# Audio tower with routed experts, one core: three tables of tiles instead of two, late results added into two planes, half of the sum of the planes placed between the tiles

## The chip, the core and the metric

One Trainium2 chip, one of its cores. The metric is the device time of one execution in microseconds, as the median of several runs. The profile is one execution more, taken by the hardware profiler.

## The reference, cut to what matters

The input has 64 sequences of 125 steps. A windowed linear layer with ReLU and a norm gives `h` with 64 x 121 = 7744 rows ("tokens") of 128 numbers. An attention layer follows, and then a layer of 16 experts with routing:

```python
h = _L0_tok_ref(x, W, b, gamma, beta)                  # conv over 5 steps, relu, batch norm
h = h + _L0_attn_ref(_layernorm(h), Wq, bq, ...)       # 8 heads, residual inside as well
h = h + _L0_ffn_ref(_layernorm(h), Wr, br, Wgate, bgate, W1, W3, W2)

# _L0_ffn_ref: top-2 groups of 4, in each the top-2 experts of 4, each cut by top-p 0.9
tw = _routing_weights(xf, Wr, br, Wgate, bgate)        # (7744, 16), up to 4 weights not zero
for e in range(16):
    out = out + tw[:, e:e+1] * ((silu(xf @ W1[e]) * (xf @ W3[e])) @ W2[e])
```

A token has between one and four experts, and the result of each is added to its row.

## The kernel before, in words

Everything is in one function, `audio_tower`, with one block of instructions for each engine; semaphores order the work. It has three stages.

**Stage 1, the conv** (lines 806 to 815 on PE). Beside it the expert weights are split into two float32r halves each and stored to `halves_w`.

**Stage 2, the attention in steps.** The function `steps` (L401) runs `step(n, ...)` for n = -6 to 72 and `route(g, v)` with n = 17 + 8g + v, up to n = 73. One step handles one sequence of 121 tokens, with the pieces of several neighbouring sequences in flight. On DVE a step (L1124 to L1214) has some twenty small instructions: L1144 adds the bias to the 20 routing logits of one sequence; L1185 and L1187 make `shift1` and `rstd1` from the mean and the inverse deviation of one sequence; L1190 and L1195 are the two layer norms (`xn` from PSUM, `xn2` from SBUF), as `tensor_scalar` with two per-partition scalars. The inverse deviations come from POOL (L743), two sequences at a time. After each 8 sequences a group is complete: `route_part` 0 to 7 (L1243 to L1341) computes the routing of the group on DVE, spread over the steps by `parts_of` (L105: parts in v = 0 to 4 and part 0 of the next group in v = 7). `to_rows` (L1343) writes the slots. POOL then scatters the rows of that group to the DRAM tensor `routed` with indirect DMAs (L770, 32 for a group, 4 in a step, `scatters_by` L134), so that each expert's rows lie together in its own region. The last group (7) is routed behind the steps; part 3 of it ends with L1302, and right behind it comes `x_rest(0, 0)` (L1448), the first DVE instruction of tile 0.

**The tables.** A tile is 512 rows of one expert. Which expert and which rows tile t has is worked out on the chip. Table 1 (`early_tiles` L1394, run at group index 5, v = 5; spread by a matmul at v = 6, read and finished at v = 7) takes 12 whole tiles from the rows of the first 6 groups. Table 2 (`late_tiles` L1404, run inside tile 0 and finished in tile 1) takes all the rest. This execution has 37 tiles.

**Stage 3, the tiles.** The function `tiles` (L435) gives the order on every engine: tiles 0 to 11, a wait for table 2, tiles 12 to 15, and then rounds of four tiles in nested loops with an `If` for each round, and a remainder. In a tile (PE L953, ACT L1081, DVE L1482) the rows are transposed (L934), and for each of 4 chunks c there are a gate and an up product (L920 to L922, 3 matmuls each, since every operand is in two halves), `silu` on ACT (L1086), the product `hid` on DVE (L1488), its halves (L1067 on ACT, L1453 on DVE) and the down product. Gate and up have two PSUM banks each: chunk c needs that `hid` of chunk c-2 is done (L962). The result is transposed back, weighted on DVE (L1477) and scattered by POOL with four indirect DMAs (`add_rows` L783, L788) to the DRAM tensor `planes`. It has four planes of 7744 rows: pick k of a token is written, plainly, to plane k. Planes 1 to 3 are filled with zeros during stage 2 (12 stores of 968 KB, L563). POOL starts with `add_rows` only when all 256 scatters have been issued; the first 12 tiles have result buffers of their own, later ones share four (`result_at` L486, wait in L1464).

SP's queue (L500 on) loads everything. In stage 3 it first issues the weights of tile 0 (L588), waits for the scatters of 6 groups (L589), loads the rows of tile 0, and then weights and rows of tiles 1 to 3; then come 16 stores of padding rows, 328 KB each (L594 to L599), then the loads of tile 4 and on, each when the tile four before it is done.

**The end** (L621 to L633 on SP, L1514 to L1520 on DVE). When every result has landed, 16 parts of 968 KB (4 planes x 4 parts) are loaded through a ring of 8 buffers, DVE adds each to the attention result that was loaded at tile 15 (128 x 1936 for a part), and each finished part is stored. The order of part i is column part c = i // 4, plane k = i % 4:

```python
for i in range(PARTS * PICKED):
    here = resid_flat[:, i // PICKED, :]
    dve.wait_ge(plane_in[i % SUM_RING], 16 * (i // SUM_RING + 1))
    if i % PICKED:
        dve.wait_ge(summed, i)
    nc.vector.tensor_tensor(here, here, plane_part[i % SUM_RING], ALU.add).then_inc(summed, 1)
```

## Time and profile before

| | |
|---|---|
| Median of 3 runs | 940.53 us (939.9 to 941.44) |
| The profiled execution's own time | 940.12 us |
| Its span, first to last instruction | 938.3 us |
| Busy: PE, DVE, ACT, POOL | 733.1, 743.4, 584.4, 540.2 us |
| Mean granted TensorE clock | 0.916 |
| Moved by DMA | 195.67 MB, mean 209 GB/s |

The span is counted from the first to the last instruction; the 1.8 us that the execution's own time has more lie around it. PE is the matmul engine, DVE the vector engine, ACT the scalar engine, POOL the general one, SP the one that issues DMAs ("SPq" is its queue). L12 is line 12 of the kernel before. In a timeline, the bracket at the end of a line is how long the engine sat idle ahead of the instruction and what released it; instructions of DVE overlap slightly, so the distance between two starts is what one costs in the queue, and the second number is its own duration.

### The profile page before, as it was taken

The page shows a single profiled execution, that of the slowest core. Times are in us where ns is not written, and L with a number is a line of the kernel's source. Part 1 is how long each engine was busy: PE and PEld are TensorE (multiplying, and loading weights), DVE is VectorE, ACT ScalarE, POOL GpSimd, SP SyncE. Part 2 cuts the span into 40 slices and gives each one's busy share as a digit, 9 for nine tenths or more (in the row PEclk, how much of TensorE's full clock was granted, in tenths as well). Part 3 has the DMA queues.
Part 4 walks back from the last instruction along what each step waited for, and adds up shares of the span by engine and source line. Part 5 has one row for each costly group of instructions (what it writes and reads, how often), then busy time and mean ns, then how long its engine had stood idle before and what let it go on. Part 6 is the DMA issues. An engine that isn't in the chain of part 4 may idle for free.

```text
span 938.3 us, 17531 instructions
## 1 busy us (share of the span) xinstructions
PE 733.1 (78%) x4700; PEld 548.7 (58%) x4700; DVE 743.4 (79%) x2151; ACT 584.4 (62%) x1500; POOL 540.2 (58%) x609
## 2 busy tenths in 40 slices
PE   6957888878786878787631799999999999998200
PEld 2315666656665666565521678888788888876200
DVE  0458998999999999999783688888788888886295
ACT  1437999979797989798511356666666666664100
POOL 2057655127777767787777777887445454544400
PEclk9978999999899999999855899999999999999655
DMA  8888764448332323232346997768766766663299
GB/s 217 345 328 316 261 208 185 171 148 282 102 89 63 84 56 87 61 99 65 82 113 235 372 325 253 281 231 355 298 249 213 256 217 247 231 232 107 87 424 366
DMA packets 59448, 195.67 MB, mean 209 GB/s; under 512 B 13236, under 2 KB 30189, under 8 KB 52333
## 3 DMA queue, kind: packets, MB, share of 16 engines
q1 hardware_dynamic: 42268, 164.34, 48.9%
q0 software_dynamic: 17104, 30.44, 10.6%
q8 instruction: 34, 0.56, 0.2%
q14 instruction: 42, 0.34, 0.1%
HBM read 109.73 MB, written 80.98 MB: 203 GB/s over the span
## 4 chain that ended last, share of the span: by engine, by line
PE 40%; POOL 17%; DVE 14%; issue 10%; DMA 8%; ACT 6%; SPq 3%; DVEq 0%; POOLq 0%; ACTq 0%
POOL routed L770 14%; DMA resid<-planes 4%; PE scores_ps L920 3%; PE scores_ps L921 3%; PE scores_ps L922 3%; PE pt_ps L921 3%; PE pt_ps L922 3%; PE pt_ps L920 3%; DVE row_low L1177 3%; PE proj_ps L813 2%; ACT probs L1021 2%; PE dve_ps L813 2%; PE act_ps L934 2%; PE dve_ps L950 2%; PE o_ps L922 2%
## 5 line engine op out<-in xcount | busy, mean ns | idle before, releaser
L770 POOL DMA_INDIRECT routed<-rows_all,slots x256 | 265.2, 1036 | 81.8 <-issue 81.8
L788 POOL DMA_INDIRECT planes<-resid,out_ids x148 | 155.2, 1049 | 39.5 <-issue 35.1
L1067 ACT ACTIVATE hid_hi<-resid 128x512 fp32r<-128x512 f32 x148 | 93.7, 633 | 109.1 <-DVE resid L1488 109.1
L1021 ACT ACTIVATE probs<-scores_ps,row_low 121x121 f32<-121x121 f32 x512 | 137.5, 408 | 2.1 <-DVE row_low L1177 1.8
L1488 DVE TENSOR_TENSOR resid<-resid,pt_ps 128x512 f32<-128x512 f32 x148 | 101.7, 687 | 42.0 <-PE pt_ps L922 32.8
L1453 DVE TENSOR_TENSOR hid_lo<-resid,hid_hi 128x512 fp32r<-128x512 f32 x148 | 102.7, 694 | 20.6 <-ACT hid_hi L1067 17.0
L1086 ACT ACTIVATE resid<-scores_ps 128x512 f32<-128x512 f32 x148 | 88.5, 598 | 36.7 <-PE scores_ps L922 35.0
L1050 ACT ACTIVATE v_heads<-act_ps,bv_heads,head_mask 128x121 f32<-128x121 f32 x256 | 101.4, 568 | 0.0
L841 PE MATMUL scores_ps<-v_heads,q_cm 64*121 64x484 f32 x256 | 70.1, 619 | 25.8 <-ACT probs L1021 24.4
L1177 DVE TENSOR_REDUCE row_low<-scores_ps 121x8 f32<-121x968 f32 x64 | 74.1, 1157 | 3.2 <-PE scores_ps L841 2.6
L866 PE MATMUL pt_ps<-ident,probs 121*121 121x121 f32 x512 | 75.0, 292 | 0.0
L1029 ACT ACTIVATE probs_t<-pt_ps 121x484 f32<-121x484 f32 x128 | 71.5, 660 | 1.5 <-PE pt_ps L866 1.5
L858 PE MATMUL o_ps<-probs_t,v_tok 121*32 121x121 f32 x1024 | 40.1, 273 | 41.1 <-DVE att L1170 41.1
L866 PEld LDWEIGHTS pt_ps<-ident,probs 121*121 121x121 f32 x512 | 62.7, 195 | 12.0 <-issue 12.0
L920 PE MATMUL scores_ps<-x_hi,w_slot 128*128 128x512 f32 x148 | 65.8, 445 | 4.6 <-issue 2.8
L754 POOL TENSOR_TENSOR marker<-eps_t 128x1 f32<-128x1 f32 x37 | 8.9, 240 | 93.6 <-DVE resid L1477 93.3
L921 PE MATMUL scores_ps<-x_lo,w_slot 128*128 128x512 f32 x148 | 59.5, 402 | 0.0
L922 PE MATMUL scores_ps<-x_hi,w_slot 128*128 128x512 f32 x148 | 59.2, 400 | 0.0
L921 PE MATMUL pt_ps<-x_lo,w_slot 128*128 128x512 f32 x148 | 59.0, 399 | 0.0
L922 PE MATMUL pt_ps<-x_hi,w_slot 128*128 128x512 f32 x148 | 58.8, 397 | 0.0
L920 PE MATMUL pt_ps<-x_hi,w_slot 128*128 128x512 f32 x148 | 58.5, 395 | 0.0
L858 PEld LDWEIGHTS o_ps<-probs_t,v_tok 121*32 121x32 f32 x1024 | 24.4, 109 | 51.9 <-issue 46.2
(220 smaller groups left out, 1904.9 us busy)
## 6 DMA issues: line engine op xcount, KB each, us to landing
w_slot<-halves_w SPq DMA_DIRECT2D x38, 1536.0 KB, 7.3
halves_w<-w_slot SPq DMA_DIRECT2D x14, 1536.0 KB, 6.0
rows_all<-routed SPq DMA_DIRECT2D x38, 328.0 KB, 7.0
planes<-zeros SPq DMA_DIRECT2D x12, 968.0 KB
w_raw<-expert_w SPq DMA_DIRECT2D x11, 768.0 KB, 8.4
conv_in<-planes SPq DMA_DIRECT2D x8, 968.0 KB, 13.8
resid<-planes SPq DMA_DIRECT2D x8, 968.0 KB, 19.1
routed<-pad_rows SPq DMA_DIRECT2D x16, 328.0 KB, 10.3
```

What stands on the lines that cost most here:

```text
L770: pool.indirect_dma_start(out=routed, out_offset=bass.IndirectOffsetOnAxis(ap=slots[:, g, i:i + 1], axis=0), in_=rows[:, g * R + i % R, :] ...
L788: pool.indirect_dma_start(out=planes, out_offset=bass.IndirectOffsetOnAxis(ap=out_ids[:, at, s:s + 1], axis=0), in_=y_rows[:, at, s, :], i ...
L866: mm = pe.transpose(pt_ps[0:SEQ, h // 4, (h % 4) * SEQ:(h % 4 + 1) * SEQ], probs[:, (u - 1) % 2, h, :], ident[0:SEQ, 0:SEQ])
L920: pe.matmul(ps, w_h, x_h, start=start, stop=False)
L921: pe.matmul(ps, w_h, x_l, start=False, stop=False)
L922: return pe.matmul(ps, w_l, x_h, start=False, stop=stop)
L1021: ex = nc.scalar.activation(probs[:, u % 2, h, :], scores_ps[0:SEQ, h // 4, (h % 4) * SEQ:(h % 4 + 1) * SEQ], ACT.Exp, bias=row_low[:, u % ...
L1050: cp = nc.scalar.activation(v_heads[:, u % 2, h, :], vT_ps, ACT.Identity, bias=bv_heads[:, h:h + 1], scale=head_mask[:, h:h + 1])
L1067: nc.scalar.activation(hid_hi[:, c, :], hid[:, c % 2, :], ACT.Copy).then_inc(hid_hi_done, 1)
L1177: nc.vector.tensor_reduce(row_low[:, p, :].rearrange("p (a h) -> p a h", a=2), scores_ps[0:SEQ, :, 0:4 * SEQ].rearrange("p a (h j) -> p a ...
L1453: nc.vector.tensor_tensor(hid_lo[:, c, :], hid[:, c % 2, :], hid_hi[:, c, :].bitcast(F32), ALU.subtract).then_inc(hid_ready, 1)
L1488: nc.vector.tensor_tensor(hid[:, c % 2, :], silu[:, c % 2, :], up_ps[c % 2], ALU.mult).then_inc(hid_done, 1)
```

## The change

- Constants: table 1 and table 2 are now both early and have 6 tiles each; table 1 comes from the rows of 5 groups (at group index 4), table 2 from those of 6 groups (index 5), and the rest is table 3. `early_tiles` and `late_tiles` become one function, `tiles_of(k)`, which keeps in `early_done` how many tiles each expert has given so far.
- SP loads the weights of tiles 0 and 1 within the attention steps (group index 6, v = 1), and the rows of tiles 0 and 1 when the scatters of 5 groups have landed. Before the loads of tile 6 it waits for those of group 6. The 16 padding stores are written four at a time ahead of the loads of tiles 8 to 11.
- Results of tiles 0 to 13 are written plainly to four planes, as before; those of tile 14 and later are added by the indirect DMA (`compute_op`) to plane t % 2. Before the adds of tile 16 and later POOL waits until those of the tile two before have landed. All four planes are now filled with zeros (16 stores).
- `tiles` has four rounds of four tiles (16 to 31) written out, each in an `If`, before the loops. Behind each round DVE sums planes 2 and 3 of one column part (`sum_mid`), loaded by SP (`load_mid`) into two buffers. SP and POOL first wait that the plain results of tiles 0 to 13 have landed. At the end only planes 0 and 1 are loaded and summed, 8 parts.
- In the attention steps on DVE: the logits of 4 sequences are read at once, `shift1` and `rstd1` are made for 2 sequences at once, and `xn` and `xn2` are `scalar_tensor_tensor` with the inverse deviation broadcast as a second tensor.

The core of the diff:

```diff
-EARLY_GROUPS = 6
-EARLY_TILES = 12
+TABLE_GROUPS = (5, 6)
+TABLE_TILES = 6
+EARLY_TABLES = len(TABLE_GROUPS)
+EARLY_TILES = EARLY_TABLES * TABLE_TILES
+MID_ROUNDS = 4
+LOOP_TILES = SURE_TILES + MID_ROUNDS * ROWS
+PLAIN_TILES = SURE_TILES - 2
-ZEROED = (PICKED - 1) * PARTS
-SUM_RING = 8
+ZEROED = PICKED * PARTS
+ADDED_PLANES = 2
+SUM_RING = ADDED_PLANES * PARTS
+MID_RING = 2
...
+            if before_rounds is not None:
+                before_rounds()
+            for r in range(MID_ROUNDS):
+                with eng.If(SURE_TILES + r * ROWS < rounds_end):
+                    for u in range(ROWS):
+                        tile(SURE_TILES + r * ROWS + u, u)
+                if between is not None:
+                    between(r)
             with eng.Fori(0, ROUND_BLOCKS) as k:
-                with eng.If(k * (BLOCK * ROWS) + SURE_TILES < rounds_end):
+                with eng.If(k * (BLOCK * ROWS) + LOOP_TILES < rounds_end):
...
+        def plain_landed(eng):
+
+            eng.wait_ge(added_early, (EARLY_TILES - ROWS) * 16 * SUB)
+            for k in range(ROWS):
+                eng.wait_ge(added[k], len([t for t in range(PLAIN_TILES) if result_at(t, t % ROWS) == k]) * 16 * SUB)
...
+                    load_weights(0, 0)
+                    load_weights(1, 1)
             steps(sp, step, route, unrolled=True)
-            load_weights(0, 0)
-            sp.wait_ge(scattered[0], 16 * SCATTERS * EARLY_GROUPS + 16)
+            sp.wait_ge(scattered[0], 16 * SCATTERS * TABLE_GROUPS[0] + 16)
             load_rows(0, 0)
-            for t in range(1, ROWS):
+            load_rows(1, 1)
+            for t in range(2, ROWS):
...
+                if is_tile_no(t, TABLE_TILES):
+                    sp.wait_ge(table_ready, 2)
+                    sp.wait_ge(scattered[1], 16 * SCATTERS * (TABLE_GROUPS[1] - TABLE_GROUPS[0]))
+                if isinstance(t, int) and EARLY_TILES - PAD_STEPS <= t < EARLY_TILES:
+                    write_pads((t - EARLY_TILES + PAD_STEPS) * (EXPERTS // PAD_STEPS), EXPERTS // PAD_STEPS)
...
+            def load_mid(r):
+                if r == 0:
+                    plain_landed(sp)
+                for k in range(ADDED_PLANES, PICKED):
+                    i = r * (PICKED - ADDED_PLANES) + k - ADDED_PLANES
+                    if i >= MID_RING:
+                        sp.wait_ge(summed, i - MID_RING + 1)
+                    sp.dma_start(mid_part[i % MID_RING], plane_flat[k][:, r, :]).then_inc(plane_in[i % MID_RING], 16)
...
             def add_rows(t, u):
                 pool.wait_ge(y_rows_ready, t + 1)
+                if since(t, PLAIN_TILES + 2):
+                    pool.wait_ge(added[(u - 2) % ROWS], added_before(t - 2, u - 2) + 16 * SUB)
...
+                    if plain:
+                        pool.indirect_dma_start(out=planes, out_offset=to, in_=y_rows[:, at, s, :], in_offset=None).then_inc(landed, 16)
+                    else:
+                        pool.indirect_dma_start(out=planes, out_offset=to, in_=y_rows[:, at, s, :], in_offset=None,
+                                                compute_op=ALU.add).then_inc(landed, 16)
...
-                if has3:
-                    nc.vector.tensor_tensor(logits[:, (u - 9) % R, :], logit_ps,
-                                            route_b, ALU.add).then_inc(logits_done, 1)
+                if has3 and (n - 9) % LOGIT_RING == LOGIT_RING - 1:
+                    first = (n - 9) % R - (LOGIT_RING - 1)
+                    nc.vector.tensor_tensor(logits[:, first:first + LOGIT_RING, :], logit_ps,
+                                            route_b.unsqueeze(1).broadcast_to([SEQ, LOGIT_RING, LOGITS]), ALU.add).then_inc(logits_done, 1)
...
-                    nc.vector.tensor_scalar(xn2[:, r2, :], resid[:, n - 7, :], mv[:, then, 1, 0:1], rstd[:, then, 1:2],
-                                            ALU.subtract, ALU.mult).then_inc(xn2_ready, 1)
+                    nc.vector.scalar_tensor_tensor(out=xn2[:, r2, :], in0=resid[:, n - 7, :], scalar=mv[:, then, 1, 0:1],
+                                                   in1=rstd[:, then, 1:2].broadcast_to([SEQ, D]),
+                                                   op0=ALU.subtract, op1=ALU.mult).then_inc(xn2_ready, 1)
...
+            def sum_part(i, c, part, landed, count):
+                here = resid_flat[:, c, :]
+                dve.wait_ge(landed, count)
+                if i:
+                    dve.wait_ge(summed, i)
+                nc.vector.tensor_tensor(here, here, part, ALU.add).then_inc(summed, 1)
+
+            def sum_mid(r):
+                if r == 0:
+                    dve.wait_ge(resid_in, 16)
+                for k in range(PICKED - ADDED_PLANES):
+                    i = r * (PICKED - ADDED_PLANES) + k
+                    sum_part(i, r, mid_part[i % MID_RING], plane_in[i % MID_RING], 16 * (i // MID_RING + 1))
+            tiles(dve, tile, finish, unrolled=True, between=sum_mid)
+            for i in range(SUM_RING):
+                before = MID_SUMS // MID_RING if i < MID_RING else 0
+                sum_part(MID_SUMS + i, i // ADDED_PLANES, plane_part[i], plane_in[i], 16 * (before + 1))
```

## Rows read from the trace of the kernel before

**Rows 1.** The page, chain that ended last: shares of the span by engine
```profile
PE 40%; POOL 17%; DVE 14%; issue 10%; DMA 8%; ACT 6%; SPq 3%; DVEq 0%; POOLq 0%; ACTq 0%
```

**Rows 2.** Windows: stretch, length, busy us of each engine (instructions), clock, DMA share, GB/s
```profile
206.00:306.00 100.00, 81.07 (x745) 62.12 (x744) 92.73 (x370) 87.09 (x276) 76.95 (x84) 0.97 0.44 132
...
680.00:817.00 137.00, 136.79 (x653) 110.77 (x654) 114.93 (x237) 85.73 (x149) 65.94 (x74) 1.00 0.67 235
...
880.00:938.00 58.00, 0.00 (x0) 0.00 (x0) 34.80 (x16) 0.00 (x0) 3.86 (x4) 0.50 0.85 348
```

**Rows 3.** Waits of the SP queue (total, times, longest), and chain of waits before tile 0
```profile
SPq L551 <- DMA routed<-rows_all,slots: 15.3, 1, 15.3
...
504.48 3.25 DMA rows_all<-routed
```

**Rows 4.** Timeline of DVE before the first tile: start, us, instruction, idle before and releaser
```profile
495.63 0.43 DVE L1302 TENSOR_TENSOR_SCAN sel_upto<-no_carry,sel 121x128 bf16<-121x128 f32 x1
509.55 0.69 DVE L1448 TENSOR_TENSOR x_lo<-act_ps,x_hi 128x512 fp32r<-128x512 f32 x1 [13.49 <-ACT x_hi L1073]
...
516.72 0.68 DVE L1488 TENSOR_TENSOR resid<-resid,pt_ps 128x512 f32<-128x512 f32 x1
```

**Rows 5.** Timeline of PE, tile 1 and near the last tile
```profile
516.87 1.12 PE L934 MATMUL act_ps<-ident,rows_all 128*128 128x128 f32 x4 [3.41 <-DMA rows_all<-routed]
...
861.40 0.47 PE L920 MATMUL scores_ps<-x_hi,w_slot 128*128 128x512 f32 x1 [2.85 <-issue]
...
865.39 0.63 PE L921 MATMUL scores_ps<-x_lo,w_slot 128*128 128x512 f32 x1
```

**Rows 6.** Timeline of DVE, pieces of an attention step and of the table
```profile
405.00 0.15 DVE L1185 SCALAR_TENSOR_TENSOR shift<-mv,rstd 121x1 f32<-121x1 f32 x1
...
405.13 0.40 DVE L1190 TENSOR_SCALAR xn<-dve_ps,mv,rstd 121x128 f32<-121x128 f32 x1
405.45 0.34 DVE L1195 TENSOR_SCALAR xn<-resid,mv,rstd 121x128 f32<-121x128 f32 x1
...
407.47 0.18 DVE L1144 TENSOR_TENSOR logits<-o_ps,rowp 121x20 f32<-121x20 f32 x1
407.56 0.28 DVE L1153 BATCH_NORM_STATS2 stat<-resid 121x6 f32<-121x128 f32 x1
...
453.19 0.17 DVE L1372 TENSOR_TENSOR n_tiles<-next_row,region 128x16 f32<-128x16 f32 x1
...
456.70 0.34 DVE L1140 SCALAR_TENSOR_TENSOR resid<-dve_ps,shift,resid 121x128 f32<-121x128 f32 x1
```

**Rows 7.** Instructions of L1356, durations ns min/median/max, first and last start
```profile
L1356 DVE SCALAR_TENSOR_TENSOR rows_all<-picks,plane_g x8: 277/281/285, 202.9 to 516.4; 121x128 f32<-121x128 f32 x8
```

**Rows 8.** Timeline of DVE and of PE, one tile of the steady stage
```profile
583.82 0.69 DVE L1488 TENSOR_TENSOR resid<-resid,pt_ps 128x512 f32<-128x512 f32 x1 [0.36 <-PE pt_ps L922]
...
586.70 0.47 PE L920 MATMUL scores_ps<-x_hi,w_slot 128*128 128x512 f32 x1
...
593.04 0.69 DVE L1488 TENSOR_TENSOR resid<-resid,pt_ps 128x512 f32<-128x512 f32 x1 [0.36 <-PE pt_ps L922]
```

**Rows 9.** Instructions of L788, timeline of POOL, and chain of waits after it
```profile
L788 POOL DMA_INDIRECT planes<-resid,out_ids x148: 954/959/1473, 588.2 to 883.8; - x148
...
882.57 0.96 POOL L788 DMA_INDIRECT planes<-resid,out_ids  x1 [0.30 <-issue]
...
883.83 2.23 DMA planes<-resid,out_ids
```

**Rows 10.** Timelines of the SP queue and of DVE, the last stage
```profile
886.77 2.04 SPq L629 DMA_DIRECT2D conv_in<-planes  x4
...
891.48 4.46 DVE L1520 TENSOR_TENSOR rows_all<-rows_all,conv_in 128x1936 f32<-128x1936 f32 x2 [14.03 <-DMA conv_in<-planes]
896.84 2.18 DVE L1520 TENSOR_TENSOR rows_all<-rows_all,conv_in 128x1936 f32<-128x1936 f32 x1 [0.89 <-DMA conv_in<-planes]
...
928.48 4.50 DVE L1520 TENSOR_TENSOR rows_all<-rows_all,resid 128x1936 f32<-128x1936 f32 x2 [0.17 <-DMA resid<-planes]
```

More of the change, by code:

```diff
@@ L92 @@
 NORM_LAG = 2
+LOGIT_RING = 4
 def is_group(g, only):
@@ L433, in rows_landed, with tiles @@
             return (b - u % 2) * 8 + 16
-        def tiles(eng, tile, finish, late=None, unrolled=False):
+        def tiles(eng, tile, finish, late=None, unrolled=False, before_rounds=None, between=None):
             for t in range(EARLY_TILES if unrolled else ROWS):
@@ L799, in _ @@
             pool.wait_ge(table_ready, 1)
-            tiles(pool, tile, finish, unrolled=True)
+            tiles(pool, tile, finish, unrolled=True, before_rounds=lambda: plain_landed(pool))
         @block.tensor
@@ L1412, in late_tiles @@
                 table_step(nc.vector.tensor_tensor(jump[:, 0:last], lead[:, 1:EXPERTS], lead[:, 0:last], ALU.subtract))
-                spread_over(2, jump[:], EARLY_TILES, TABLE - EARLY_TILES)
+                if early:
+                    table_step(nc.vector.tensor_tensor(early_done[:], early_done[:], take[:], ALU.add))
+                first = (k - 1) * TABLE_TILES
+                spread_over(k, jump[:], first, TABLE_TILES if early else TABLE - EARLY_TILES)
             def read_spread(k, of, first, n):
```

185 lines of the change are left out of this document (99 added, 86 removed).

## The prediction

> **What bounds the kernel now.** The page's chain of waits comes first: PE holds 40% of it, POOL 17%, DVE 14% [rows 1]. One engine at a time is in charge, so I read the windows by stage [rows 2]. In the attention steps DVE is busy 92.7 of 100 us and ACT 87.1: DVE sets the pace where routing work falls into a step, ACT in the light steps. In the steady tiles PE is busy 136.79 of 137 us, DVE only 114.9. In the last 58 us PE does nothing, DVE is busy 34.8 us and the DMA engines 0.85: additions and loads, nearly level.
>
> Between the stages lies a hole. SP waits 15.3 us for scatters, issues the rows of tile 0 at 504.48 and has them 3.25 us later [rows 3]; DVE has finished L1302 at 496.06 and sits idle 13.49 us before L1448 at 509.55 [rows 4].
>
> The sum is made against the profiled execution's own 940.12 us (span 938.3 and 1.8 around it); the median of the runs is 940.53, which adds 0.4.
>
> **A, the start of the tiles: -16.5 us.** With 5 groups in table 1, 32 scatters fewer stand before tile 0. At 1.26 us each (0.96 and a gap of 0.30, [rows 9], the nearest rows) they had landed 40 us earlier, near 464, long before SP asks. SP asks when its steps are done: 504.48 less 15.3 is 489.2. The rows land by 492.4, and from landing to L1448 it took 1.8 us before (507.73 to 509.55): 494.2. DVE reaches L1448 at 496.06, so the order on DVE ends the wait: 13.5 us saved. In tile 0, PE waited 3.41 us for the rows of tile 1 [rows 5], which now go out second. DVE's `hid` of chunk 0 at 516.72 [rows 4] stays 7.2 us behind L1448, because routing parts 4 to 7 are ahead of it; what comes after gains some 2.4 of the 3.41. The 16 padding stores no longer hold up tile 4's loads: 0.6, small and taken from idle time not shown as a row. Bounds: 13 to 18.
>
> **B, the attention steps: -1.7 us.** Saved in a DVE-bound step, from starts [rows 6]: `logits` costs 0.09 of the queue (407.47 to 407.56), 3 of 4 go: 0.07. L1185 and L1187 cost 0.13 (405.00 to 405.13), half goes: 0.065. L1190 takes 0.40, L1140, also a scalar_tensor_tensor from PSUM with a pointer scalar, 0.34: 0.05. Together 0.18. For `xn2` (L1195, 0.34) the nearest is L1356, scalar_tensor_tensor from two SBUF tensors, 0.28 without a pointer scalar [rows 7]; with the pointer some 0.34: nothing. About 40 of the 64 steps are bound by DVE (5 or 6 of 8 in a group with routing): 7.2, and 0.3 in the last steps. Added: one table more. The table's DVE work takes 3.5 us (453.19 to 456.70), 4 small instructions at 0.2 come to it, and copying and finishing it costs 1.6; the light steps that it falls into have some 1.5 us free on DVE. That is 5.0 for the new table and 0.8 more for the other: 5.8. Net 1.7. Bounds: 5 saved (the light steps hide more) to 2 lost. The weights of tiles 0 and 1 (3 MB) pass SP's queue ahead of the last rows of `xn2`; DVE needs those two steps later, so nothing, at worst 2. Four more zero stores meet a DMA share of 0.44 in that stage [rows 2]: nothing.
>
> A scalar_tensor_tensor with two fp32 SBUF inputs shows no penalty: 281 ns for 128 elements [rows 7]. The Trainium skill, Vector Engine (DVE) Microarchitecture Reference, Points that are easy to get wrong, says that this form with two non-bf16 SBUF sources halves throughput; the trace disagrees. I go by the row (rival 5 is the other case).
>
> **C, the end: -20 us.** Now: SP issues at 886.77, the first sum starts at 891.48, the third is ready at 896.84, so a load lands each 2.6 us; the last pair ends at 932.98 and the span at 938.3, 5.3 later [rows 10]. 16 additions at some 2.3 us stand in a row. With 8, loads land by about 891.5 + 7 x 2.5 = 909, the last addition ends at 911.5, and its store at 917 if alone; but three stores of 968 KB go behind the loads on the same queue, 1.5 to 3 us more: 918.5. Saved 20. Bounds: 17 to 22.
>
> **D, the sums between rounds: +12.8 us.** DVE now does 2 additions of 2.18, in place, the second behind the first: 4.5 us, four times. In the steady tiles DVE waits only 0.36 us before `hid` of a tile's chunk 0, at 583.82, which ends at 584.51; PE needs it for chunk 2 at 586.70 [rows 8]. So PE can take 2.2 of the 4.1 us by which this `hid` comes later, and is late by 2.0; the further chunks of that tile add to it since DVE runs back to back for a tile: about 2.5. DVE has 1.5 us free in a tile of 9.22 (583.82 to 593.04), enough to catch up in the three tiles before the next pair. Then the clock: behind an idle time of 2.85 us PE's matmuls run at the low level, 0.63 us in place of 0.39, for some 3.4 us [rows 5], 1.5 us lost. The gap here is shorter; I take half: 0.7. 4 x 3.2 = 12.8. Bounds: 4 x 2.0 = 8, and 4 x 4.5 = 18 (nothing hidden). SP's 8 loads are off the path: weights go out three tiles ahead.
>
> **E, the loops: +1 us.** Control flow is entered twice now (rounds at tile 16, loops at 32). The costliest jump shows 2.85 us idle [rows 5]; inside the loops nothing is seen, PE is full [rows 2]. 0 to 2.9.
>
> **F, POOL's place in the tiles: +2 us.** A tile's scatters now cost 4 x 1.26 and a marker, 5.4 us, in tiles of 9.22 [rows 8, 9]. POOL starts with tile 0's results at 588.2, behind the scatters, which do not get faster, while the tiles come 18 us earlier. So it catches up only near tile 16, where it must also wait for the landing of tiles 0 to 13 (2 to 6 us), and DVE's L1464 needs tile t-4's buffer. By my count tiles 16 to 18 wait 0 to 3 us. The accumulating form is in no row: as cheap as plain, 0; twice as dear, 6. I take 2.
>
> **G, the last adds: +2 us.** Eight adds stand behind the last tile, and the last plain one lands 2.23 us after its start [rows 9]. Unchanged it costs 0; with half again of the issue time (0.48 x 4) and a longer way 2 to 5.
>
> **Sum.** 940.1 - 16.5 - 1.7 - 20 + 12.8 + 1 + 2 + 2 = 919.7; as a median 920.
>
> **Rivals.**
> 1. *The sums starve PE in full.* Each pair costs its 4.5 us and the whole clock loss, which is 2.1 if it lasts as long as in tile 1: D = 26. For it: DVE's slack is only 1.5 us in a tile, and PE has two banks. Against: the 2.2 us between 584.51 and 586.70. 933. Chance 0.12.
> 2. *Accumulating DMAs make POOL the bound; slower than before.* They need the destination's bytes as well, and nothing in the trace shows their issue time. With 0.96 doubled a tile costs POOL 9.2 us, just the tile's pace, and the tail and backlog lose 13: 933. Tripled: 4 x 3.2 + 0.4 = 13.1, and 23 tiles lose 3.9 each, 88 us: about 1010. It makes the kernel slower than before from 2.2 us an instruction on, where 23 x 1.0 eats the gain of 20. Against: the number of rows and bytes sent from SBUF is the same. The Trainium skill, Collectives: The Full Stack, Stop 4, calls this add in the DMA engine read-read-write "with the add free in between"; no row here shows it. 0.09 for slower than before, 0.06 for 925 to 938.
> 3. *The sums nearly vanish.* PE late by 1.5 us for a pair, no clock loss, C at 22, B at 4: 908. For it: in the first steady rows PE's order has work that does not need `hid`. Chance 0.13.
> 4. *Tables from fewer groups don't give what they say.* If 5 groups had fewer than 6 whole tiles, an empty tile would cost 9.2 us, or rows of tile 6 could come late: 929 to 938. Against: 37 tiles, each expert's last half full, are some 14,800 rows; 5 of 8 groups hold 9,300, and less half a tile for each expert that leaves 10 whole tiles (an estimate). Chance 0.05.
> 5. *The second SBUF tensor of `xn2` costs DVE twice the elements.* An element costs 1.1 ns (2.18 us for 1936, [rows 10]); 128 more are 0.14 us, in 40 DVE-bound steps 5.6 us: 925. Rows 7 speak against it. Chance 0.03.
> The forecast has the remaining 0.52.
>
> **How the numbers follow.** A measurement of this kernel can tell about 0.2%, 1.9 us, from no change (942.4 and 938.6). Range: below, rival 3 with its half: 908. Above, rivals 1 and the milder form of 2 and the bounds of D, F and G together: 935. Left out: slower forms of 2, the dear end of 4, and gains beyond. Slower by over 0.2%: 0.10, nearly all of it rival 2. Within 0.2%: 0.04, the ends of rivals 2 and 4. Faster: 0.86.
>
> **What would show it.** A: L1448 of tile 0 starts right behind L1302, near 494 to 496, and no DMA wait stands before tile 1. B: the last L1302 ends within 2 us of 496. C: from the last landed add to the end some 33 us, before 52. D: between tiles 19 and 20, 23 and 24, 27 and 28, 31 and 32 PE idles about 2 us, and the distance of two tiles is 11.5 to 13 in place of 9.22 there alone. F: an idle time of DVE with POOL's adds as its releaser at tiles 16 to 18. G and rival 2: the mean of the accumulating indirect DMAs, 0.96 or near 2. The prediction is wrong in its core if the tiles start no earlier than 505, or if the middle stretch loses more than 20 us.

## The result, and the profile after

The changed kernel took 930.34 us as the median of 4 runs (927.94 to 935.59), the kernel before 940.72 us on the same chip: a ratio of 0.990 (95% interval 0.987 to 0.992). Measured twice more, on other chips, it was 0.996 (0.994 to 0.999) and 0.993 (0.990 to 0.995). The mean of the three is 0.993, so the change saves some 7 us. The forecast was 20.5. The median of 930.34 lies inside the range of 908 to 935, and so does that of the third measurement, 934.13; that of the second, 936.08, lies just above it.

The profiled execution of the changed kernel took 935.59 us (span 933.8), the longest of its four, so the ledger of the two profiles shows a gain of only 4.5 us. It is cut at starts of `x_lo`, the first thing that DVE does for a tile.

```profile
506.46 0.66 DVE L1520 TENSOR_TENSOR x_lo<-act_ps,x_hi 128x512 fp32r<-128x512 f32 x1
...
553.82 0.68 DVE L1520 TENSOR_TENSOR x_lo<-act_ps,x_hi 128x512 fp32r<-128x512 f32 x1
...
665.26 0.68 DVE L1520 TENSOR_TENSOR x_lo<-act_ps,x_hi 128x512 fp32r<-128x512 f32 x1
...
866.23 0.68 DVE L1520 TENSOR_TENSOR x_lo<-act_ps,x_hi 128x512 fp32r<-128x512 f32 x1
...
906.65 2.17 DVE L1594 TENSOR_TENSOR rows_all<-rows_all,conv_in 128x1936 f32<-128x1936 f32 x1 [18.96 <-DMA conv_in<-planes]
```

That was DVE of the changed kernel, at tiles 0, 4, 16 and 36 and at the first sum of the end. The same instructions of the kernel before (its tile 0 and first sum are in [rows 4] and [rows 10]):

```profile
558.83 0.68 DVE L1448 TENSOR_TENSOR x_lo<-act_ps,x_hi 128x512 fp32r<-128x512 f32 x1
...
669.53 0.68 DVE L1448 TENSOR_TENSOR x_lo<-act_ps,x_hi 128x512 fp32r<-128x512 f32 x1
...
856.02 0.68 DVE L1448 TENSOR_TENSOR x_lo<-act_ps,x_hi 128x512 fp32r<-128x512 f32 x1
```

| Stretch | before | after | difference | forecast |
|---|---|---|---|---|
| up to tile 0 | 509.55 | 506.46 | -3.1 | -15.2 (A's 13.5 and B's 1.7) |
| tile 0 to tile 4 | 49.28 | 47.36 | -1.9 | -3.0 (rest of A) |
| tile 4 to tile 16 | 110.70 | 111.44 | +0.7 | 0 |
| tile 16 to tile 36 | 186.49 | 200.97 | +14.5 | +15.8 (D, E, F) |
| tile 36 to the first sum of the end | 35.46 | 40.42 | +5.0 | +2 (G) |
| first sum to the end of the span | 46.8 | 27.2 | -19.7 | -20 (C) |
| sum | 938.3 | 933.8 | -4.5 | -20.4 |

Twelve of the sixteen microseconds that are missing lie ahead of tile 0, three behind the last tile. Tile 0 starts at 506.46; by the prediction's own words it is wrong in its core where the tiles start no earlier than 505. In the two other profiles of the changed kernel they start at 502.87 and 504.20. Now the places, in order.

**The table in a light step.** Timeline of DVE of the changed kernel, around the new table 1:

```profile
403.83 0.17 DVE L1448 TENSOR_TENSOR n_tiles<-next_row,region 128x16 f32<-128x16 f32 x1
...
407.99 0.36 DVE L1466 TENSOR_SCALAR spread<-ident,tile_at 128x6 f32<-128x6 f32 x2
...
409.51 0.29 DVE L1241 TENSOR_TENSOR att<-o_ps,rz 121x128 f32<-121x128 f32 x1
...
412.41 0.27 DVE L1289 TENSOR_TENSOR q_cm<-q_a,q_b 128x121 f32<-128x121 f32 x1
415.62 0.30 DVE L1205 BATCH_NORM_STATS2 stat<-dve_ps 121x6 f32<-121x128 f32 x1 [2.94 <-PE o_ps L980]
```

and of PE:

```profile
409.95 1.04 PE L926 MATMUL o_ps<-probs_t,v_tok 121*32 121x121 f32 x16 [3.26 <-DVE att L1241]
```

Twenty-one small instructions take DVE 4.4 us (403.83 to 408.26). `att`, for which PE has been waiting 3.26 us, stands behind them in DVE's order. So PE starts its part of the step late, and 3 us later DVE waits 2.94 us for PE. In this light step the free time of DVE is not a reserve: DVE and PE work by turns, and what is put into one turn delays the next.

**The end of the attention.** DVE's timeline of the changed kernel, one piece of its chain of waits, and rows of SP's queue and of PE:

```profile
493.11 0.35 DVE L1269 SCALAR_TENSOR_TENSOR xn<-resid,mv,rstd 121x128 f32<-121x128 f32 x1 [4.69 <-DMA rows_all<-xn]
...
506.12 0.42 DVE L1378 TENSOR_TENSOR_SCAN sel_upto<-no_carry,sel 121x128 bf16<-121x128 f32 x1
```

```profile
482.37 10.62 DMA rows_all<-xn
```

```profile
498.60 0.36 SPq L598 DMA_DIRECT2D rows_all<-routed  x1
```

```profile
504.57 1.12 PE L1003 MATMUL act_ps<-ident,rows_all 128*128 128x128 f32 x4 [6.81 <-DMA rows_all<-routed]
```

L1378 is the end of routing part 3, L1302 of the kernel before; it comes 10.5 us later than there [rows 4]. `x_lo` follows 0.34 us behind it: the 13.49 us in which DVE waited for the rows of tile 0 are gone, as forecast. But DVE waits 4.69 us before `xn2`. This instruction overwrites a buffer of a ring of two, so it needs the transfer of the `xn2` rows of two sequences before. That transfer was issued behind the 3 MB of weights of tiles 0 and 1, and landed after 10.62 us.

The rows of tile 0 did not land at 492.4, as forecast, but at 504.6, when PE can start with them: SP issues them at 498.60, behind the `xn2` rows that were late themselves, and they take 6.0 us where 3.25 had been taken. `x_lo` comes 1.9 us after that, at the very time at which the order on DVE lets it. So the second wait stood hidden behind the first, with nothing to spare.

**The sums between rounds.** DVE (the first of two sums in a row), PE and three windows of the changed kernel at tile 20:

```profile
706.80 2.17 DVE L1594 TENSOR_TENSOR rows_all<-rows_all,resid 128x1936 f32<-128x1936 f32 x1
```

```profile
711.99 0.47 PE L989 MATMUL scores_ps<-x_hi,w_slot 128*128 128x512 f32 x1 [1.96 <-DVE resid L1563]
...
712.68 0.63 PE L991 MATMUL scores_ps<-x_hi,w_slot 128*128 128x512 f32 x1
...
716.39 0.39 PE L990 MATMUL scores_ps<-x_lo,w_slot 128*128 128x512 f32 x1
```

```profile
700.00:709.60 9.60, 9.60 (x47) 7.78 (x46) 8.45 (x14) 4.67 (x9) 5.85 (x4) 1.00 0.83 229
712.30:715.60 3.30, 3.30 (x9) 2.36 (x8) 2.98 (x8) 2.79 (x6) 2.70 (x3) 0.51 0.94 385
716.10:725.00 8.90, 8.90 (x43) 7.13 (x42) 7.32 (x16) 5.69 (x10) 7.21 (x6) 1.00 1.00 290
```

After two sums PE stands for 1.96 us, and then its granted clock (the column behind POOL's) is 0.51, the lower of its two levels, in the next 3.3 us: matmuls of 0.63 in place of 0.40 us. The distance of these two tiles is 12.93 us (702.87 to 715.80) where it is 9.24 elsewhere: 1.96 for standing, 1.7 for the clock, four times (12.93, 12.93, 12.93, 13.04).

**POOL and the end.** The two kinds of indirect DMAs of the changed kernel (duration in ns: least, median, most), the first beside [rows 9]:

```profile
L855 POOL DMA_INDIRECT planes<-resid,out_ids x56: 963/970/1480, 595.0 to 670.8; - x56
```

```profile
L857 POOL DMA_INDIRECT planes<-resid,out_ids x92: 1556/1560/2112, 674.1 to 898.3; - x92
```

The end, from POOL's timeline, the chain of waits, and SP's timeline:

```profile
898.25 1.57 POOL L857 DMA_INDIRECT planes<-resid,out_ids  x1 [0.30 <-issue]
```

```profile
898.25 3.35 DMA planes<-resid,out_ids
```

```profile
902.04 2.03 SPq L689 DMA_DIRECT2D conv_in<-planes  x4
```

An accumulating DMA occupies POOL for 1.56 us, a plain one for 0.97. The last one lands 3.35 us after its start; the last plain one of the kernel before took 2.23 [rows 9].

### The profile page after: what moved, and what is told of

The parts are those of the page before. It is cut to its first block, busy times and chain, and to the rows that moved or that the text cites. A ratio compares the mean times of both kernels' runs of the same rounds, so it can differ in the third digit from the quotient of the medians.

```text
span 933.8 us, 17030 instructions
## 1 busy us (share of the span) xinstructions
PE 749.5 (80%) x4702; PEld 561.1 (60%) x4702; DVE 736.3 (79%) x2070; ACT 585.7 (63%) x1500; POOL 596.5 (64%) x611
## 3 DMA queue, kind: packets, MB, share of 16 engines
q0 software_dynamic: 27408, 30.44, 15.2%
## 4 chain that ended last, share of the span: by engine, by line
PE 38%; DVE 28%; issue 12%; ACT 9%; DMA 7%; POOL 3%; SPq 1%; DVEq 1%; POOLq 0%; ACTq 0%
DVE row_low L1248 4%; ACT probs L1090 3%; PE scores_ps L989 3%; PE pt_ps L991 3%; PE scores_ps L991 3%; PE pt_ps L989 3%; PE pt_ps L990 3%; PE scores_ps L990 3%; DMA rows_all<-xn 2%; DMA resid<-planes 2%; PE pt_ps L934 2%; ACT v_heads L1119 2%; PE dve_ps L1019 2%; PE o_ps L989 2%; PE o_ps L991 2%
## 5 line engine op out<-in xcount | busy, mean ns | idle before, releaser
L857 POOL DMA_INDIRECT planes<-resid,out_ids x92 | 151.6, 1648 | 25.1 <-issue 22.1
L934 PE MATMUL pt_ps<-ident,probs 121*121 121x121 f32 x512 | 76.9, 297 | 0.0
L926 PE MATMUL o_ps<-probs_t,v_tok 121*32 121x121 f32 x1024 | 42.2, 283 | 39.3 <-DVE att L1241 38.5
L855 POOL DMA_INDIRECT planes<-resid,out_ids x56 | 57.1, 1020 | 15.0 <-issue 13.0
L802 POOL TENSOR_TENSOR var_eps<-mv,eps_t 121x4 f32<-121x4 f32 (+1 forms) x37 | 7.7, 207 | 82.5 <-DVE mv L1235 75.3
L991 PE MATMUL pt_ps<-x_hi,w_slot 128*128 128x512 f32 x148 | 60.0, 406 | 0.0
L989 PE MATMUL pt_ps<-x_hi,w_slot 128*128 128x512 f32 x148 | 59.4, 401 | 0.0
```

The source lines that it names most:

```text
L857: pool.indirect_dma_start(out=planes, out_offset=to, in_=y_rows[:, at, s, :], in_offset=None, compute_op=ALU.add).then_inc(landed, 16)
L934: mm = pe.transpose(pt_ps[0:SEQ, h // 4, (h % 4) * SEQ:(h % 4 + 1) * SEQ], probs[:, (u - 1) % 2, h, :], ident[0:SEQ, 0:SEQ])
L989: pe.matmul(ps, w_h, x_h, start=start, stop=False)
L991: return pe.matmul(ps, w_l, x_h, start=False, stop=stop)
```

## The experiments

Each is an edit of the changed kernel. Kernels with the same time in the third column ran on the same chip.

| Kernel | median, us | before, same chip | ratio (95%) |
|---|---|---|---|
| changed, again | 936.08 | 940.01 | 0.996 (0.994 to 0.999) |
| weights behind the steps | 934.24 | 940.01 | 0.994 (0.992 to 0.997) |
| one early table | 932.05 | 940.01 | 0.992 (0.990 to 0.994) |
| sums spread | 923.32 | 940.01 | 0.984 (0.982 to 0.987) |
| rows first | 931.89 | 939.47 | 0.993 (0.990 to 0.995) |
| DVE edits undone | 942.04 | 939.47 | 1.003 (1.002 to 1.005) |
| late results plain | 927.46 | 939.47 | 0.988 (0.984 to 0.991) |
| sums spread, rows first | 921.44 | 939.47 | 0.982 (0.979 to 0.985) |
| sums spread, early order | 918.24 | 939.62 | 0.979 (0.977 to 0.982) |
| the same with one table | 926.32 | 939.62 | 0.985 (0.984 to 0.987) |
| second half undone | 933.25 | 939.62 | 0.993 (0.991 to 0.996) |
| sums between rounds left out | 918.81 | 939.62 | 0.979 (0.977 to 0.981) |
| changed, third time | 934.13 | 941.53 | 0.993 (0.990 to 0.995) |
| second half undone, again | 931.01 | 941.53 | 0.990 (0.988 to 0.992) |
| early order, pads two by two | 920.64 | 941.53 | 0.979 (0.977 to 0.981) |

**The changed kernel again.**

> The changed kernel once more, nothing edited, as the yardstick for the edits of it. Its own profiled execution was 935.59 us while its other runs were 927.9 to 931.2. If the 4.69 us by which DVE waited for a transfer of xn2 rows near the end of the attention stage is a matter of how transfers happen to meet, a second profile shows that wait shorter and a time near 930. If that wait is built in (two weight loads ahead of the rows in one queue), it stands again at 4 to 5 us, and the 5 us between the profile and the median have to be found elsewhere.

The wait before `xn2` was 4.68 us, so it is built in; in the third measurement it was 4.77. What differs is the rest of the attention: from the first `row_low` (an instruction that DVE runs once for each sequence) to the end of L1378, without that wait, the three profiles of this same code took 423.8, 420.6 and 424.0 us. That spread, and 9 us between single runs, bound what one profile can tell.

**Weights of tiles 0 and 1 behind the steps.**

```diff
-                    load_weights(0, 0)
-                    load_weights(1, 1)
             steps(sp, step, route, unrolled=True)
+            load_weights(0, 0)
             sp.wait_ge(scattered[0], 16 * SCATTERS * TABLE_GROUPS[0] + 16)
             load_rows(0, 0)
             load_rows(1, 1)
+            load_weights(1, 1)
```

> The weights of tiles 0 and 1 are issued behind the attention steps instead of within them. Theory (3 MB in the queue hold up the last xn2 rows, and DVE with them): the DMA wait of 4.69 us before xn2 is gone, the first x_lo comes 3 to 5 us earlier (near 502 where it was 506.5), and the time falls by 3 to 5 us, since the weights of tile 0 need about 7 us and DVE has 10 us of routing work in between. Rival (the rows are slow anyway, the weights are needed early): the wait stays or comes back in front of tile 0 or tile 1, and the time is the same or up to 3 us longer.

The rival was right. L1378 now ends 39.9 us behind the last `row_low`, where it was 44.8, so the weights were what held up the `xn2` rows. But DVE then waits for the rows of tile 0, which stand behind 1.5 MB:

```profile
498.01 0.42 DVE L1378 TENSOR_TENSOR_SCAN sel_upto<-no_carry,sel 121x128 bf16<-121x128 f32 x1
503.61 0.69 DVE L1520 TENSOR_TENSOR x_lo<-act_ps,x_hi 128x512 fp32r<-128x512 f32 x1 [5.18 <-ACT x_hi L1142]
```

**Rows of tile 0 first, then its weights**, all behind the steps.

> Behind the attention steps SP issues the rows of tile 0 first and the weights of tile 0 second, then rows and weights of tile 1. In the run with the weights in front, DVE no longer waited 4.7 us for xn2 rows, but 5.2 us in front of x_lo, because the rows of tile 0 stood behind 1.5 MB. Theory (one wait took the place of the other, both come from who is first in SP's queue): now neither stands, the last row_low and the first x_lo lie 39.5 to 41 us apart where it was 44.9, and the time falls by 4 to 5 us against the changed kernel. Rival (the weights of tile 0 are then late): PE's first product of tile 0 waits for them until 5 us after x_lo, and the time is within 1 us of the changed kernel's.

Both waits on DVE were gone (39.5 us from `row_low` to `x_lo`), and the third took their place, as the rival had it. PE, timeline:

```profile
502.63 0.77 PE L989 MATMUL scores_ps<-x_hi,w_slot 128*128 128x512 f32 x1 [4.53 <-DMA w_slot<-halves_w]
```

Its ratio, 0.993, is that of the changed kernel. My claim that the time falls by 4 to 5 us failed. From the last `row_low` to tile 4 it takes 89.3 us where the changed kernel and the order with the weights behind took 92.1 each, so some 3 us were won at most.

**The early order**, together with the spread sums that are told below:

```diff
+                if is_group(g, TABLE_GROUPS[-1]) and v == 3:
+                    load_weights(0, 0)
                 if is_group(g, TABLE_GROUPS[-1]) and v == 1:
...
-                    load_weights(0, 0)
-                    load_weights(1, 1)
+                    sp.wait_ge(scattered[0], 16 * SCATTERS * TABLE_GROUPS[0] + 16)
+                    load_rows(0, 0)
+                    load_rows(1, 1)
             steps(sp, step, route, unrolled=True)
...
-            sp.wait_ge(scattered[0], 16 * SCATTERS * TABLE_GROUPS[0] + 16)
-            load_rows(0, 0)
-            load_rows(1, 1)
+            load_weights(1, 1)
```

> The halves of sums behind single tiles, and another order in SP's queue: rows of tiles 0 and 1 (0.66 MB) in the attention steps where the weights stood, the weights of tile 0 two steps later, behind the xn2 row that DVE still waits for, the weights of tile 1 behind the steps. Before, each order left one wait of 4.5 to 5 us: for xn2 rows, for the rows of tile 0, or on PE for the weights of tile 0. Theory (it is the bytes ahead of the thing that is needed next): none of the three stands, x_lo comes 39.5 us behind the last row_low, PE's first product right behind it, and the time is 2 to 4 us below the 921.4 of the order with the rows first. Rival (3 MB and 0.66 MB have to pass in any case and only change places): the same 921 to 923, with a wait of 4 to 5 us in tile 1.

None of the three waits stands. DVE:

```profile
491.12 0.42 DVE L1385 TENSOR_TENSOR_SCAN sel_upto<-no_carry,sel 121x128 bf16<-121x128 f32 x1
491.46 0.67 DVE L1527 TENSOR_TENSOR x_lo<-act_ps,x_hi 128x512 fp32r<-128x512 f32 x1
```

`x_lo` comes 38.1 us behind the last `row_low` (44.7 in the changed kernel) and PE's first product 0.7 us later. With 918.24 us this is the fastest kernel of the study, 2.1% below the kernel before. From the last `row_low` to tile 4 it takes 85.5 us, 3.8 less than with the rows first; the same bytes passed in both. The median is 3 us lower, but the two ran on different chips and their intervals overlap (0.979 to 0.985 and 0.977 to 0.982), so the gain rests on the waits in the traces.

**One early table.** First in the changed kernel (`TABLE_GROUPS = (6,)`, `TABLE_TILES = 12`), then in the fastest one, the weights of tile 0 at v = 3 again but the rows of tile 0 behind the steps.

> One early table of 12 tiles from 6 groups in place of two of 6 from 5 and 6 groups; everything else of the change stays. Theory (the new table costs the attention stage 6.5 us and the start gains 13.5): the attention ends 6 to 7 us earlier than in the changed kernel, but the first x_lo has to wait for the rows of tile 0 again, to 505 to 510, and the time is 0 to 4 us longer than that of the changed kernel. Rival (the shortfall has nothing to do with the table): the attention ends where it did, and the time is 10 to 14 us longer.

> As the run beside it, but with one early table of 12 tiles from 6 groups: rows of tile 0 come when the scatters of 6 groups have landed, so behind the steps. It settles what three tables are worth, which medians and profiles of the earlier pair put on different sides (932.1 against 936.1, but x_lo at 510 against 503). Theory (by the traces): the attention ends 6 us earlier, the rows of tile 0 hold x_lo back to about 431 us behind the first row_low where three tables have 421, and the time is 6 to 10 us longer than that of the run beside it. Rival (by the medians): it is 0 to 4 us shorter.

In the first pair the profile has what the theory says, at its low end: the attention takes 423.1 us (5.1 of them the wait for `xn2` rows) where it took 428.5 in the changed kernel, and `x_lo` waits again:

```profile
501.12 0.43 DVE L1378 TENSOR_TENSOR_SCAN sel_upto<-no_carry,sel 121x128 bf16<-121x128 f32 x1
509.95 0.69 DVE L1520 TENSOR_TENSOR x_lo<-act_ps,x_hi 128x512 fp32r<-128x512 f32 x1 [8.41 <-ACT x_hi L1142]
```

But the medians are on the other side, 4 us below the changed kernel, and that profile (937.37) is the longest of its seven runs. The second pair is clear in both: one table costs 8.1 us more, within the 6 to 10 expected, and the intervals do not overlap. Why the first pair's medians stand as they do stays open.

**DVE edits undone.**

> The four small edits on DVE in the attention steps are undone (logits one sequence at a time, shift and rstd1 one at a time, xn and xn2 as tensor_scalar with two pointer scalars); all else is the changed kernel. Theory (they save about 4 us by the starts of row_low, not the 7.2 of the prediction, since in the light steps PE or ACT set the pace): the 53 steps up to the first table take 325 to 326 us from the first row_low where the changed kernel took 320 to 323, and the time grows by 2 to 5 us. Rival 1 (the prediction's 7.2 us): it grows by 7 or more. Rival 2 (the second tensor costs DVE more than the rest saves): it falls.

The attention without the wait for rows took 428.2 us, against a median of 421.2 (415.7 to 424.0) in the thirteen profiles that have these edits and three tables: 7.0 us. That is rival 1 by the trace, the prediction's 7.2. The median of the runs is 6 and 8 us above those of the changed kernel on two other chips; by the ratios it is 0.010 above the mean of its three, 9 to 10 us. My corrected estimate of 4 us was wrong for this pair: it stopped ahead of the table. The edits save 4.1 us up to the last instruction of the table (332.6 us from the first `row_low`, against a mean of 328.5), and the rest in the steps behind it.

This run also lets the two prices be taken apart. There is one `row_low` for each of the 64 sequences, and the new table's work stands right behind the 55th. The kernel before, and then the one with the edits undone:

```profile
403.92 1.17 DVE L1177 TENSOR_REDUCE row_low<-scores_ps 121x8 f32<-121x968 f32 x1
...
458.01 1.16 DVE L1177 TENSOR_REDUCE row_low<-scores_ps 121x8 f32<-121x968 f32 x1
```

```profile
403.80 1.17 DVE L1248 TENSOR_REDUCE row_low<-scores_ps 121x8 f32<-121x968 f32 x1
...
466.13 1.15 DVE L1248 TENSOR_REDUCE row_low<-scores_ps 121x8 f32<-121x968 f32 x1
```

| us | 1st to 55th `row_low` | 55th to 64th | 64th to the end of routing part 3, without the wait for rows |
|---|---|---|---|
| before: no edits, one early table | 325.6 | 54.1 | 38.1 |
| no edits, two early tables | 325.7 | 62.3 | 40.2 |
| edits, two early tables, mean of 13 profiles (least to most) | 321.6 (319.6 to 323.2) | 59.4 (57.9 to 60.7) | 39.9 (38.2 to 40.4) |
| edits, one early table, two profiles | 322.5, 320.2 | 54.1, 54.8 | 41.4, 39.3 |

Ahead of the new table the edits save 4.0 us. In the nine steps with it, it costs 8.2 us without the edits and 5.0 with them; without the new table the edits save nothing there.

**Sums spread over the tiles.** One half (968 columns) of a plane part behind each tile from 17 on, where two whole ones stood behind every fourth; each tile of DVE has its own `If`.

```diff
+                    for u in range(ROWS):
+                        with eng.If(SURE_TILES + r * ROWS < rounds_end):
+                            tile(SURE_TILES + r * ROWS + u, u)
+                        behind(r * ROWS + u)
...
+            def behind(j):
+                if j >= 1:
+                    sum_piece(j - 1)
+                if j == MID_ROUNDS * ROWS - 1:
+                    sum_piece(j)
```

> The 8 sums of planes 2 and 3 are cut into 16 halves (968 elements each, about 1.1 us) and one stands behind each of tiles 17 to 31 on DVE, the last two behind tile 31, each tile of DVE in an If of its own. Theory (a pair of 4.45 us costs 3.7 us because DVE has only 1.5 us free in a tile, PE then idles 2 us and its clock falls): a half fits into the free time, the tiles keep their pace of 9.22 us, PE does not idle, and the time falls by 12 to 15 us. Rival (what costs is the place of the sum behind the last piece of a tile, or the split control flow): each tile loses some 0.9 us or more, and the time falls by less than 5 us.

The median is 12.8 us lower. Tiles 16 to 36 account for 8.3 of them (199.9 in the profile of the changed kernel beside it, 191.7 here); the rest lies in other stretches, within what profiles of one code differ by. DVE, one tile of it:

```profile
713.15 1.16 DVE L1611 TENSOR_TENSOR rows_all<-rows_all,resid 128x968 f32<-128x968 f32 x1
...
718.86 0.69 DVE L1526 TENSOR_TENSOR x_lo<-act_ps,x_hi 128x512 fp32r<-128x512 f32 x1
...
722.71 1.16 DVE L1611 TENSOR_TENSOR rows_all<-rows_all,resid 128x968 f32<-128x968 f32 x1
...
728.42 0.68 DVE L1526 TENSOR_TENSOR x_lo<-act_ps,x_hi 128x512 fp32r<-128x512 f32 x1
```

A tile takes 9.57 us where it took 9.23, so a half of 1.1 us costs 0.34; the pace of 9.22 that I had expected was not kept, but PE's clock stays at 1.00 from tile to tile.

With the rows first as well:

> The two edits that each take one loss away together: halves of the sums behind single tiles, and the rows of tile 0 first in SP's queue behind the attention. Theory (the losses are independent, one at the start of the tiles, one within them): 16 to 18 us below the changed kernel, near 919, the time that the prediction gave to the change itself. Rival (the start gain is lost again on the way, since POOL comes to the results of the first tiles later in relation to them): 11 to 13 us below, as with the spread sums alone.

921.44: only 2 us below the spread sums alone (on another chip), since PE's wait for weights had taken the place of the others.

**The sums left out.**

> The changed kernel with the eight sums between the rounds cut to 8 elements each, so planes 2 and 3 are not summed; loads and waits stay. Theory (a pair of full sums costs 3.7 us, 2.0 of PE standing and 1.7 of its low clock): the distance of the tiles behind a round falls from 12.93 to 9.3 and the time by 14 to 15 us. Rival (some of the loss is the jump between the written-out rounds or the loads beside them): a distance of 10.5 or more stays, and the time falls by less than 10.

The distances behind the rounds are 9.26, 9.25 and 9.26 us and, where the loops begin, 9.84. Tiles 16 to 36 take 185.99 us, 15.0 less than in the changed kernel's first profile, and 0.5 less than in the kernel before, so neither the written-out rounds nor the eight loads cost anything that shows. The ratio is 0.014 below the mean of the changed kernel's three, 13 us.

**Late results plain.**

> Results of tiles 14 and later are written plainly to their plane instead of being added; the sums of experts of these tiles are left out, all else stands, the wait of POOL for the landing of two tiles before too. Theory (an accumulating indirect DMA takes 1.65 us of POOL where a plain one takes 1.0, and that is hidden except behind the last tile): the pace of the tiles is the same, the last add is issued 4 to 5 us sooner behind the last tile, and the time falls by 4 to 6 us. Rival (the accumulation also loads the DMA engines or memory and slows the loads of tiles, or the landing of the last adds): it falls by over 8 us, with shorter tile distances or a landing under 2.5 us in place of 3.3. Rival (nothing hangs on it): within 1 us.

The pace of the tiles is the same. From tile 36 to the first sum of the end it takes 35.23 us, 5.2 less than in the changed kernel, and its ratio is 0.005 below the mean of the changed kernel's three, 5 us, though the intervals overlap: the 5.2 us rest on the trace.

**Second half undone**, twice: all results plain to four planes, 16 parts at the end, no rounds written out.

> Everything that concerns the sums is undone: all results written plainly to four planes, no sums between the tiles, 16 parts at the end as before, no rounds written out. Tables, DVE edits and SP's order are those of the changed kernel. Theory (28 us saved and 28 us lost: the end is 20 us shorter, but four pairs of sums cost 15, the accumulating DMAs 4 to 5 behind the last tile, and the new end starts behind them): the time is within 2 us of the changed kernel's, so near 935, and the whole gain of the change comes from its first half. Rival (the prediction: C, D, E, F and G together are -2.2 us and the first half gives 18): about 922. Rival (the first half gives nothing): near 940.

> The changed kernel unedited, on the same chip as the run without its second half. Its ratio to the kernel before was 0.990 (0.987 to 0.992) the first time and 0.996 (0.994 to 0.999) the second, which do not overlap. Theory (the second half gives nothing, the rest is spread between executions and chips): between 0.990 and 0.996, and within 2 us of the run beside it. Rival (the second half loses): 3 us or more above the run beside it.

> The kernel whose second half is undone (plain results, all 16 parts summed at the end), unedited, beside the changed kernel. Its ratio was 0.9933 on another chip. Theory: again near 0.993, 6 to 7 us below the kernel before, and within 2 us of the changed kernel. Rival (the second half gains, as the sum of the prediction has it): 2 us or more above the changed kernel.

The ratio was 0.993 and 0.990; side by side on one chip it is 931.01 against 934.13 for the changed kernel, with intervals that overlap. The traces say the same: from the start of tile 16 to the end of the span the changed kernel takes 268.5, 267.4 and 267.5 us in its three profiles, these two runs 266.6 and 265.7, the kernel before 268.8. So the planes, adds and sums, of which the end alone is 20 us shorter, give nothing together, or lose up to 3 us. The gain comes from the tables and the DVE edits.

**Padding stores two by two**, `PAD_STEPS = 8`, in the fastest kernel.

> The spread sums and the early order of rows and weights, and the 16 padding stores two at a time ahead of tiles 4 to 11 instead of four at a time ahead of tiles 8 to 11. In all but one of the profiles of three tables PE waits 2 to 3 us for the rows of tile 10 (2.2 us in the run with the early order; 0.25 us in the first profile of the changed kernel). Theory (four stores of 328 KB and the loads of a tile do not fit into one tile beside the scatters): the wait is gone, all distances between tiles 4 and 16 are 9.2 to 9.5, and the time falls by 2 us. Rival (the stores are as much in the way two by two): the same 918, with the wait elsewhere, or longer by 1 to 3 us since stores now stand before the loads of tile 4.

The wait at tile 10 is gone and tiles 4 to 16 keep 9.2 us. But at tile 18 DVE waits for POOL's adds to leave a result buffer, where the fastest kernel waited 0.66 us:

```profile
685.20 0.29 DVE L1545 TENSOR_REDUCE w_row<-rows_all 128x8 f32<-128x128 f32 x1 [3.10 <-DMA planes<-resid,out_ids]
```

The ratio is the same 0.979. This is the wait that the prediction had as F.

## Why the prediction was wrong, and where it was right

The forecast gain of 20.5 us is twice that of the first measurement, five times that of the second and three times the mean. By its own steps:

**A, right in its outcome, not in each step.** The wait of 13.49 us vanished and the order on DVE ended it, as said; with the loads in order three tables are worth 8.1 us net of their cost. But the rows landed 12 us later than the 492.4 forecast, and only because DVE was late too did this cost nothing: that part is luck. The distance from tile 0 to tile 1 fell by 2.0 of the 2.4. The padding stores gave 0.8 at tile 4 (9.23 where it was 10.05). From tile 1 to tile 2 1.1 us were lost, which no term had: there PE waits for the burst of the last table, longer than before, as its rows of the kernel before and of the changed one say:

```profile
530.63 0.51 PE L830 MATMUL dve_ps<-spread,ones_f 128*128 128x142 f32 x2 [4.00 <-DVE spread L1391]
```

```profile
525.51 0.84 PE L898 MATMUL dve_ps<-spread,ones_f 128*128 128x142 f32 x2 [4.97 <-DVE spread L1466]
```

And at the new place of the stores PE waits 0.25 to 2.6 us for the rows of one of the tiles 9 to 11 in most profiles: tiles 4 to 16 take 111.4 to 113.7 us where they took 110.7, and 110.9 with the stores two by two. I costed the move only where they left.

**B, wrong in two steps, together 12 us of the 16.** The first is the sentence "The weights of tiles 0 and 1 (3 MB) pass SP's queue ahead of the last rows of `xn2`; DVE needs those two steps later, so nothing, at worst 2". The right place was named and the price was not worked out. In the last steps DVE starts an `xn2` every 2.8 to 4.9 us, so two steps are 6 to 7.5 us, and the rows needed 10.62; the wait was 4.7 us where 0 was forecast. The order of three sorts of bytes in one queue decided: each simple order left a wait of 4.5 to 5 us, and only the fourth none.

The second is "the light steps that it falls into have some 1.5 us free on DVE" and "about 40 of the 64 steps are bound by DVE". The attention without the wait for rows took 421.2 us (median of 13) against 417.8 in the one profile of the kernel before: 3.4 lost (6.0 in the first profile) where 1.7 were to be saved. By the table above, the edits saved 4.0 us where 7.5 were forecast, so fewer steps were bound by DVE than I counted. The new table cost 5.0, as forecast for it, but only beside the edits: without them 8.2, and with the table in place the edits are worth 7.0. The two prices depend on each other and are not to be added. The last part, behind the 64th `row_low`, is 1.8 us longer, where 0.3 were to be saved and 0.8 had been put down for the other table. It is as long with the edits undone, so it is not theirs. DVE waits there for PE 2.73 us in the first step and 3.09 in the second (1.51 and 2.37 before), as behind the new table; that the longer burst of the other early table causes this too is argued, not shown.

The argument on `xn2` held: its form with two SBUF tensors takes 343 ns, as `tensor_scalar` did (0.34, [rows 6]). The Trainium skill, Vector Engine (DVE) Microarchitecture Reference, Points that are easy to get wrong, says that this form with two non-bf16 SBUF sources halves throughput; these 343 ns do not show it.

**C, right:** -19.7 for -20.

**D, right in mechanism, mis-sized:** 3.7 for a pair in place of 3.2. PE stands for 1.96 (2.5 forecast), and the lower clock then costs 1.7 (0.7 forecast): I took half of the loss in [rows 5] because the gap was shorter, and it was more than the whole of 1.5.

**E and F, forecast 3, measured nothing:** entering the loops costs 0.3 more than before at tile 32 (9.84 for 9.54), but 1 less at tile 16 (9.94 for 10.89), and without the sums tiles 16 to 36 take 0.5 us less than before. So D alone cost 14 to 15 us where 12.8 were forecast, and that the stretch came out at 14.5 for 15.8 is luck: a term too small and two too large. No wait for POOL came at tiles 16 to 18 of the changed kernel, whose tile 16 starts 203.5 us behind the last `row_low`; with the early order that is 198.9 and the wait 0.66, in the last experiment 197.8 and 3.10.

**G, mis-sized:** 5.0 in place of 2, the upper end of its bounds. The adds take 1.56 us of POOL, 0.6 more than plain ones, eight times behind the last tile, and the last lands in 3.35 instead of 2.23. The Trainium skill, Collectives: The Full Stack, Stop 4, has the add itself as free between read and write; the run with plain writes shows that issue and landing were not, at 5 us behind the last tile, while the tiles' pace did not change. Rival 2 had the right operation at a lower price than it needed.

## What to carry to other kernels

A load that is issued early passes everything behind it in its queue: list what will be waiting for each transfer there, and compare its size with the time until that need, not only with its own deadline. Prices of single edits add up only while the same engine sets the pace with all of them: one more table cost 8.2 us without the edits and 5.0 with them. Of a burst on one engine ask who waits behind it, as idle time in a ring of two engines is not free. Work for an engine with 1.5 us free in a tile goes in pieces that fit: a pair of sums, 4.4 us of DVE, cost 3.7 us in one lump and 4 x 0.34 us as four halves. Over the whole stretch that is 14 us against 5.7.

## What the hardware showed that was not expected

An accumulating indirect DMA of 128 rows takes POOL 1.56 us, a plain one 0.97. Behind a stand of 1.96 us PE's granted clock was 0.51, its lower level, over the next 3.3 us, and 0.53 to 0.54 behind the other three pairs of sums. Executions of one program on one chip differ by 9 us (930.75 to 939.82, the changed kernel) and by 11 (913.17 to 924.11, the fastest kernel); of the changed kernel's, five of the six with a mean clock of 0.906 to 0.911 are the five longest.
